# The later units of the experts and the last two layers: 3 and 1 sequences instead of 2 and 2

**Trace summary.** How to read it: one execution, slowest core, us unless ns; L and a number is a source line. 1 busy time by engine, 2 the same in 40 slices (tenths; PEclk the granted TensorE clock), 3 DMA queues, 4 the chain that set the end, 5 groups by cost and what they waited for, 6 DMA issues and landing times.

```text
span 207.1 us, 3928 instructions
## 1 busy us (share of the span) xinstructions
PE 182.2 (88%) x1353; PEld 133.3 (64%) x1353; DVE 126.5 (61%) x433; ACT 104.4 (50%) x211; POOL 37.3 (18%) x67
## 2 busy tenths in 40 slices
PE   7779389915899989999999999999999999979764
PEld 5548256412634444445468898899988988759654
DVE  2746854999854776667502467338469378687451
ACT  2420131611234656675769752435676467786570
POOL 1699910760000120000000000004002010210100
PEclk9955755875557999999999999999999999999997
DMA  5176000000077600000000000000000000000100
GB/s 161 39 212 199 0 2 5 0 0 0 9 147 171 159 3 0 3 0 5 0 3 0 0 0 3 2 3 2 0 3 0 0 0 3 0 2 3 51 25 25
DMA packets 8567, 6.42 MB, mean 31 GB/s; under 512 B 1365, under 2 KB 7781, under 8 KB 8549
## 3 DMA queue, kind: packets, MB, share of 16 engines
q1 hardware_dynamic: 8549, 6.18, 11.6%
HBM read 4.87 MB, written 1.31 MB: 30 GB/s over the span
## 4 chain that ended last, share of the span: by engine, by line
issue 58%; DVE 13%; PE 10%; DMA 5%; ACT 5%; SPq 4%; POOL 4%; POOLq 0%; ACTq 0%
PE ps L979 7%; DVE qbd L765 4%; DVE xn L685 4%; DMA fb2s<-in_L_ffn_b_dram 2%; DMA x<-in_x_dram 2%; POOL rstd L500 1%; POOL xn L494 1%; DVE stats L670 1%; PE ps L999 1%; DMA scratch_k<-part 1%; DVE x L725 1%; SPq L399 1%; PE ps L1019 1%; SPq L386 1%; SPq L400 1%
## 5 line engine op out<-in xcount | busy, mean ns | idle before, releaser
L604 ACT ACTIVATE vpad<-ps,cols 128x256 f32<-128x256 f32 (+1 forms) x48 | 24.0, 541 | 22.2 <-PE ps L979 22.2
L979 PE MATMUL ps<-w2s,vpad 128*128 128x128 f32 x256 | 32.7, 276 | 0.6 <-ACT vpad L604 0.3
L979 PEld LDWEIGHTS ps<-w2s,vpad 128*128 128x128 f32 x256 | 30.9, 191 | 2.0 <-issue 0.9
L877 DVE SCALAR_TENSOR_TENSOR vpad<-ps,comb,vpad 128x128 f32<-128x128 f32 x64 | 18.4, 343 | 20.3 <-PE ps L979 20.3
L567 ACT ACTIVATE pexp<-ps 128x512 f32<-128x512 f32 x32 | 19.1, 595 | 16.5 <-PE ps L979 16.1
L771 DVE TENSOR_REDUCE nmax<-ps 128x4 f32<-128x512 f32 x32 | 21.4, 685 | 6.9 <-PE ps L979 6.7
L979 PE MATMUL ps<-kst,qbd 128*128 128x128 bf16 x128 | 14.4, 247 | 7.6 <-DVE qbd L765 3.9
L979 PE MATMUL ps<-mla_hi,w_lo 128*128 128x256 f32 (+1 forms) x48 | 18.2, 379 | 0.3 <-ACT vpad L604 0.3
L979 PEld LDWEIGHTS ps<-kst,qbd 128*128 128x128 bf16 x128 | 9.0, 109 | 13.3 <-issue 12.6
L979 PE MATMUL ps<-mla_hi,w_hi 128*128 128x256 f32 (+1 forms) x48 | 15.3, 318 | 0.0
L979 PE MATMUL ps<-mla_lo,w_hi 128*128 128x256 f32 (+1 forms) x48 | 15.3, 318 | 0.0
(11 more groups left out here) (209 smaller groups left out, 352.1 us busy)
## 6 DMA issues: line engine op xcount, KB each, us to landing
w1s<-in_L_ffn_w_dram SPq DMA_DIRECT2D x1, 1024.0 KB, 5.3
x<-in_x_dram SPq DMA_DIRECT2D x2, 256.0 KB, 3.8
qbd<-scratch_q SPq DMA_DIRECT2D x4, 96.0 KB
kst<-scratch_k SPq DMA_DIRECT2D x4, 96.0 KB
ctxn<-in_ctx_dram SPq DMA_DIRECT2D x1, 308.0 KB
wqv<-in_L_xattn_W_qv_dram SPq DMA_DIRECT2D x1, 256.0 KB, 3.8
f1s<-in_L_ffn_W_dram SPq DMA_DIRECT2D x1, 256.0 KB, 4.3
f2s<-in_L_ffn_W_dram SPq DMA_DIRECT2D x1, 256.0 KB, 4.1
```

The source lines that it names most:

```text
L604: act.activation(hT[:, k % 2, c, 0:n], ps[:, h1_bank(k, c), 0:n], ACT.Gelu, bias=cols[:, e * F0 + c:e * F0 + c + 1]).then_inc(s["gelu_ok"], 1)
L877: dve.scalar_tensor_tensor(out=x2[:, a + i, :], in0=ps[:, 2 + k % 2, i * D:(i + 1) * D], scalar=comb[:, a + i, e:e + 1], in1=x2[:, a + i, ...
L979: return nc.tensor.matmul(dst, lhsT, rhs, start=start, stop=stop)
```

**Starting point.**

| | before |
|---|---|
| median of three runs | 209.2 us |
| the profiled execution's own time | 209.2 us |
| its span | 207.1 us |
| TensorE matmuls busy | 182.2 us (88%) |
| TensorE weight loads busy (overlap the matmuls) | 133.3 us (64%) |
| VectorE busy | 126.5 us (61%) |
| ScalarE busy | 104.4 us (50%) |
| GpSimd busy | 37.3 us (18%) |
| mean granted clock of TensorE | 0.885 |

**Reference program.**

```python
# second layer, its second half: 8 experts, every token through all, weighted by its top two
h1 = jnp.einsum('bsd,edf->ebsf', mla_out, w1) + b1[:, None, None, :]      # 128 -> 256
h1 = jax.nn.gelu(h1, approximate=False)
h2 = jnp.einsum('ebsf,efd->ebsd', h1, w2) + b2[:, None, None, :]          # 256 -> 128
moe_out = jnp.einsum('bse,ebsd->bsd', combine, h2)
x = hs + 0.3 * moe_out
# third layer, on layernorm(x) of each sequence and its 77 context rows
A = jax.nn.softmax(Sim, axis=2)
hq_hat = jnp.einsum('bij,bjd->bid', A, decoder_hq)
hc_hat = ...  # softmax over the tokens of max(Sim), times the tokens: one row a sequence
hcq = jnp.concatenate([encoder_hc, hq_hat, encoder_hc * hq_hat, encoder_hc * hc_hat], axis=-1) @ W_qv + b_qv
# fourth layer, on layernorm(x): one expert of width 512, weighted by a softmax router
h = jax.nn.gelu(xf @ W1[eid] + b1[eid], approximate=False)
y = (h @ W2[eid] + b2[eid]) * probs[:, eid:eid + 1]
```

**Modification.** The second unit has three sequences and the third has one. The stage p5_f2:1,2, the output product of the second unit's third sequence, is put behind p5_f2:1,0, and p5_f2:2,1 goes. Everything else follows from UNITS.

```diff
-UNITS = ((0, HALF), (HALF, HALF // 2), (HALF + HALF // 2, HALF // 2))
+UNITS = ((0, HALF), (HALF, HALF - 1), (BATCH - 1, 1))
...
             p5_f1:1,0 p4_out:2 p5_f1:1,1 p5_f1:1,2 p5_f1:1,3 p5_T:2 p4_outd:2 p5_ln:2 p5_norm:2 p5_f2:1,0
-            p5_router:2 p5_prob:1 p5_f2:1,1 p5_prob:2 p5_exp:2 p5_f1:2,0 p5_end:1 p5_end:2 p5_f1:2,1 p5_f1:2,2
-            p5_f1:2,3 p5_f2:2,0 p5_f2:2,1
+            p5_f2:1,2 p5_router:2 p5_prob:1 p5_f2:1,1 p5_prob:2 p5_exp:2 p5_f1:2,0 p5_end:1 p5_end:2 p5_f1:2,1 p5_f1:2,2
+            p5_f1:2,3 p5_f2:2,0
```

**Predicted.** TensorE was taken to bound the experts. Narrow products +3.0, last output matmuls -1.75, shorter steps -1.0, lost cover and longer second unit +1.5 make about +1.7 us: 210.9 us, 8 in 10 between 207.4 and 215.0.

**Effect.** Run time went up by 2.2%.

The changed kernel is slower. Single executions of either kernel differ by up to a tenth, mostly by how long TensorE stands at half clock (mean granted clock 0.81 to 0.90 over the twelve after), so of the twelve of each only those within 1.5% of the kernel's fastest are compared: their ratio is 1.0219 (95% interval 1.0113 to 1.0325), on 209.2 us about 4.6 us. The interval lies above 1, so the direction is clear; it reaches from about 2.4 to 6.8 us. The forecast of 210.9 us had the direction and too small a size. The profiled execution of the changed kernel took 212.76 us with a span of 210.7 us, against 209.2 us with a span of 207.1 us before.

A forecast was written before the change was run, and what follows sets the result against it.

The forecast's parts named there:

- The premise that TensorE sets the pace in the experts: In the experts TensorE is the bound, busy for 7.00 of the 7.00 us shown, at full clock.
- The price of the narrow products: In the eight experts, a 384- plus 128-column pair costs 0.28 us instead of 0.23; 48 pairs add 2.4 us.
- The fear that a 128-column product might take as long as a 512-column one: Split matmuls of the lone sequence: at 0.23 us each, 60 of them would add 7 us, partly hidden.
- The lost cover and the longer second unit: Experts and tail: the lone sequence hides fewer waits, the unit of three runs longer before the last router; 1.5 us back.
- The gain at the end: Tail: last output matmuls fall to one sequence, saving about 1.75 us; the last unit's shorter vector and scalar steps save 1 us.
- narrow products in the last layer: Last layer: 12 pairs of split matmuls at 0.05 us more each, adding 0.6 us.
- The way to a faster kernel that the forecast named: Tail of short steps, TensorE often idle: last unit's steps shrink 3 us more than allowed, ending at 207.8 us; faster 0.27.

**Why the prediction had the direction right and the size too small.**

The forecast was about +1.7 us; measured were about +4.6 us (ratio 1.0219, interval 1.0113 to 1.0325). From the first expert matmul of the second unit on, the two traces differ by 5.06 us: 4.83 in the experts and 0.23 behind them.

**The main cause.** Where the experts took three sequences instead of two, TensorE was busy without a gap, and that stage grew from 13.19 to 18.70 us, by 5.51 us. The stage of the lone sequence should have given most of it back and shrank from 24.28 to 23.60 us, by only 0.68 us, because waits and not TensorE's work hold it. Together the experts lose 4.8 us, and a stretch at half clock behind them takes back what the shorter end brings. With the experts alone in 4, 3 and 1 and the later layers in 4, 2 and 2 they still lose 3.65 us.

**The premise that TensorE sets the pace in the experts: right for the second unit, only in part for the last.** The row that the forecast read it from, 7.00 us busy of 7.00, was taken inside the last unit's stage; over that whole stage TensorE was busy for 23.38 of 24.28 us. With 3.7 us of its work left out there, in the kernel before, the experts became only 2.22 us shorter.

**The price of the narrow products: right.** The forecast said that a split product of 128 columns would cost about 0.11 us as one of 256 does, so that 384 and 128 columns cost 0.28 us where two times 256 cost 0.23. The trace after has 0.17 and 0.11 us, and 48 such pairs make 48 x (0.1745 + 0.114 - 0.23) = 2.8 us of TensorE's time; forecast were 2.4. Run over 256 columns instead of 128, the lone sequence's products stood 0.12 us apart, and its stage took 23.78 us instead of 23.60: the columns are all but free. The Trainium skill, "TensorE: Matmul & The Clock Gate", section "LDWEIGHTS (loading the stationary operand)", says that the time of a weight load in ns goes by the columns of the stationary operand, about their number divided by 1.2; as an estimate that is 107 ns for 128 columns. The trace agrees, with 0.11 us from start to start. The fear that a 128-column product might take as long as a 512-column one did not come true.

**The lost cover and the longer second unit: somewhat too small.** The forecast knew that a lone sequence gives TensorE less to hide other engines' waits behind, and put 1.5 us on that and the longer second unit, over experts and tail together. Of the 4.8 us in the experts, the 2.8 us of narrow products leave 2.0 us. With only the experts in 4, 3 and 1, about 0.85 us of these were there (3.65 less 2.8); the other 1.2 us came when the third and fourth layers too had three sequences in their second unit. TensorE's idle time in the lone stage went from 0.90 us to 1.27 and then to 1.77 us. About 0.45 us is a matter of where the stages are cut: with one sequence in the last unit, four fewer matmuls of 0.11 us each stand in the last expert's output product, which is counted to the tail, and four more stand ahead of it. The waits are for VectorE's softmax steps of the third layer of the units ahead and for ScalarE's gelu. They hold the stage: with 3.6 us of TensorE's work left out of it, it became 0.54 us shorter, about 1.0 us with all that half clock at its end may have hidden. So even without the narrow products' price the lone stage could hardly have been shorter, and the terms of the forecast don't simply add: work that is taken from a stage held by waits brings little back.

**The gain at the end: there, but the clock took it. This is the step that failed: the forecast put nothing on a change of the granted clock.** It expected 1.75 us from the last output matmuls and 1.0 us from shorter steps, less 0.6 us for narrow products in the last layer. The output matmuls went from 3.51 to 2.08 us, by 1.43 us, with TensorE at half clock both before and after; at full clock, in other traces, the same matmuls took 2.05 and 1.16 us, so that the gain there is 0.89 us. Where TensorE kept full clock from the experts to the last output matmul, the part behind the experts took 32.06 us with two sequences in the last unit (the kernel before, with two of the three split products of that unit's first expert matmul left out) and 30.11 us with one (the changed kernel, with those products run over 256 columns): a gain of about 1.95 us, not far from what was expected. But in the changed kernel's trace it took 33.70 us against 33.47 before, as TensorE was at half clock for 6.8 us just there. That costs 3.6 us after (33.70 less 30.11) against 1.4 before (33.47 less 32.06), so some 2.2 us more: most of what the forecast missed.

A second trace of the changed kernel had a stretch of about 7 us in the same place (33.74 us). Nor is it only in the traces: over the eight executions of each kernel that have a clock on record and lie within 1.5% of the fastest, the mean granted clock was 0.907 before and 0.890 after. With the lone sequence's products run over 256 columns, one trace had no such stretch and one had one of less than 4 us, and that kernel's ratio to before was 1.0136 (1.0096 to 1.0175) where the changed kernel had 1.0246 (1.0189 to 1.0303) on the same chip: about 1%, some 2 us, with more work for TensorE. What sets the stretch off isn't settled: the two traces over 256 columns differ from each other, and in the trace before, too, TensorE falls to half clock at the very end.

The way to a faster kernel that the forecast named, a tail whose last steps shrink by 3 us more, did not come about (it gave 207.8 us for it; its sum less 3 us is 207.9): the tail shrank by no more than was forecast even at full clock, and could not make good 4.8 us in the experts.

**What to carry to other kernels.**

When work is split unevenly to shorten the end, price both halves by the engine that binds them: the larger unit pays in full where TensorE has no gap, and the smaller one gives back only down to the waits that its work had covered. To learn which holds a stage, leave some of its work out and see how much time goes with it, in both kernels. And price a tail at both levels of the clock if its rows are at half clock: halving the last output matmuls here brought 1.43 us at half clock and 0.89 us at full clock. A new half-clock stretch of 6.8 us took back more than the whole shorter tail had brought.

**What the hardware did that was not expected.**

In the changed kernel's trace TensorE was granted half its clock (1.2 GHz) for 6.8 us. Ahead of that it had been at full clock and busy for 21.83 of 23.60 us, with no wait over 0.6 us, and then for 1.9 us without a gap. Two products of 512 columns went from 0.23 to 0.43 us apart. The same kernel with twice the columns in the lone stage's products, at 23.78 us for that stage, had no such stretch in one trace and one of less than 4 us in the other.
